# Causal mask inside the maximum instruction on VectorE, and a chain of one-input maxima

## The edit

The units of one head whose keys end at the diagonal (16 of the 38 units of a group, 256 in all) no longer get a mask product. VectorE reads them with one instruction that adds the mask, now 512 columns wide with zeros ahead of the triangle, and takes the maximum; it writes the sum back to the bank. The units of two heads keep the mask product. `pm` has a new layout that also holds the negated maxima, and the three small instructions become reductions with one input. TensorE's turn reads `pm`.

```diff
--- before.py
+++ after.py
@@ -407,8 +407,11 @@
 
 UNITS = max_units()
 NU = len(UNITS)
+MASKED = [m for m, (heads, ((i, k0, keys, _), *more)) in enumerate(UNITS)
+          if len(heads) == 1 and k0 + keys == (i + 1) * P]
 HALF = NU // 4 * 2
 NBK = 3
+LOWEST = -3.0e38
 
 
 def unit_keys(m):
@@ -455,8 +458,7 @@
         for g in range(1, NSL):
             add_slot(slots, s, g)
         qg, kg, vg, loaded = slots["q"], slots["k"], slots["v"], slots["loaded"]
-        pm = s.sb("pm", [P, 2, TB + TC, GH])
-        nh = s.sb("nh", [P, GH, 2, TB], F32R)
+        pm = s.sb("pm", [P, 2, 2, GH, 2 * TB])
         mt = s.sb("mt", [GH * 2 * TB, P], F32R)
         ot = s.sb("ot", [P, CH])
         sums = s.sb("sums", [P, 2, TC, GH, VW])
@@ -641,15 +643,15 @@
                     whole = all(keys == P and k0 == i * P for i, k0, keys, _ in pieces_of)
                     if whole:
                         pe.matmul(out[:, 0:squares * P].rearrange("p (s k) -> p s k", k=P), identb[:],
-                                  future[:].unsqueeze(1).to_broadcast([P, squares, P]), start=True, stop=False)
+                                  future[:, CH - P:CH].unsqueeze(1).to_broadcast([P, squares, P]), start=True, stop=False)
                     for n, (i, k0, keys, h) in enumerate(pieces_of):
-                        diag = k0 + keys == (i + 1) * P and not whole
+                        diag = m not in MASKED and k0 + keys == (i + 1) * P and not whole
                         end = (n + 1) * keys
                         ins = pe.matmul(out[:, end - keys:end], qg[slot][:, h // 2, i * P:(i + 1) * P],
                                         kg[slot][:, h, k0:k0 + keys], start=not whole,
                                         stop=not diag and (not whole or n == squares - 1))
                         if diag:
-                            ins = pe.matmul(out[:, end - P:end], identb[:], future[:], start=False, stop=True)
+                            ins = pe.matmul(out[:, end - P:end], identb[:], future[:, CH - P:CH], start=False, stop=True)
                     return ins
 
                 def max_turn(b, g, half, out):
@@ -658,7 +660,7 @@
                         return pe.nop()
                     pe.wait_ge(nh_done, at(b, g, 1, 1))
                     settle(pe, keep["passed"])
-                    return pe.transpose(out[0:GH * 2 * TB, 0:P], nh[:].rearrange("p h k t -> p (h k t)").bitcast(F32), ident[:])
+                    return pe.transpose(out[0:GH * 2 * TB, 0:P], pm[:, g % 2, 1].rearrange("p h x -> p (h x)"), ident[:])
 
                 def turn_out(b, g, c, out):
 
@@ -790,30 +792,34 @@
                     heads, pieces = UNITS[m]
                     _, _, keys, place = pieces[0]
                     h, src = heads[0], src[:, 0:unit_keys(m)]
+                    place += TC * (place >= TC)
+                    if m in MASKED:
+                        return dve.tensor_tensor_reduce(src, src, future[:, CH - keys:CH], 1.0, LOWEST, ALU.add, ALU.max,
+                                                        pm[:, g % 2, 0, h, place:place + 1])
                     if len(pieces) > 1:
-                        return dve.tensor_reduce(pm[:, g % 2, 0:TB + 1:TB, h:h + 3:2],
+                        return dve.tensor_reduce(pm[:, g % 2, 0, h:h + 3:2, 0:TB + TC + 1:TB + TC].rearrange("p h s -> p s h"),
                                                  src.rearrange("p (s h k) -> p s h k", h=2, k=keys), AX.X, ALU.max)
                     if len(heads) > 1:
-                        return dve.tensor_reduce(pm[:, g % 2, place, h:h + 3:2],
+                        return dve.tensor_reduce(pm[:, g % 2, 0, h:h + 3:2, place],
                                                  src.rearrange("p (h k) -> p h k", k=keys), AX.X, ALU.max)
-                    return dve.tensor_reduce(pm[:, g % 2, place, h:h + 1], src, AX.X, ALU.max)
+                    return dve.tensor_reduce(pm[:, g % 2, 0, h, place:place + 1], src, AX.X, ALU.max)
 
                 def negate(b, g, n, at_b, stage):
 
-                    q = pm[:, g % 2]
+                    top, high, low = pm[:, g % 2, 0], pm[:, g % 2, 1, :, 0:TB], pm[:, g % 2, 1, :, TB:2 * TB]
                     if stage == 0:
                         for i in range(n - NBK, n):
                             dve.wait_ge(bank_read[i % NBK], turns(at_b, i) + 1)
-                        dve.tensor_tensor(q[:, TC:TB], q[:, TC:TB], q[:, TB:TB + TC], ALU.max).then_inc(pm_done, 1)
+                        dve.tensor_reduce(top[:, :, TC:TB], top[:, :, TB:2 * TB].rearrange("p h (k t) -> p h t k", k=2), AX.X,
+                                          ALU.max).then_inc(pm_done, 1)
                     elif stage == 1:
                         dve.wait_ge(pm_done, at(b, g, 1, 1))
-                        dve.tensor_scalar(nh[:, :, 0].rearrange("p h t -> p t h"), q[:, 0:TB], -1.0, None, ALU.mult
+                        dve.tensor_reduce(high.bitcast(F32R), top[:, :, 0:TB].unsqueeze(3), AX.X, ALU.max, negate=True
                                           ).then_inc(nh_hi, 1)
                     else:
                         dve.wait_ge(nh_hi, at(b, g, 1, 1))
-                        first_part, rest = (nh[:, :, k].rearrange("p h t -> p t h") for k in range(2))
-                        dve.scalar_tensor_tensor(rest, q[:, 0:TB], -1.0, first_part, ALU.mult, ALU.subtract
-                                                 ).then_inc(nh_done, 1)
+                        pair = pm[:, g % 2, :, :, 0:TB].rearrange("p k h t -> p h t k")
+                        dve.tensor_reduce(low, pair, AX.X, ALU.add, negate=True).then_inc(nh_done, 1)
 
                 def job(b, g, what, n):
                     kind, more, m = what
@@ -1578,7 +1584,7 @@
         s = Store(nc, ctx, "keep")
         keep = {"ident": s.sb("ident", [P, P]), "passed": s.sem("passed"),
                 "stored": [s.sem(f"stored{u}") for u in range(2)],
-                "identb": s.sb("identb", [P, P], BF16), "future": s.sb("future", [P, P], BF16)}
+                "identb": s.sb("identb", [P, P], BF16), "future": s.sb("future", [P, CH], BF16)}
 
         keep["y"] = s.sb("y", [P, B * NG + 1, TB, GH * HS])
         with ExitStack() as inner:
@@ -1608,7 +1614,7 @@
     from concourse.bass_utils import run_bass_kernel_spmd
 
     w = {k.replace("L0_attn_", "").replace("L0_ffn_", ""): np.asarray(a) for k, a in inputs.items()}
-    future = np.triu(np.full((P, P), -1e30, np.float32), 1)
+    future = np.concatenate([np.zeros((P, CH - P), np.float32), np.triu(np.full((P, P), -1e30, np.float32), 1)], axis=1)
     arrays = {
         "x": w["x"].reshape(N, C),
         "wz": np.concatenate([w["W_dq"].T, w["W_dkv"].T], axis=1),
```

## What the kernel has to compute

```python
# attention, per batch of 4 (T = 1024 tokens, 16 heads, latent of 64), on the layer-normed x
k_eff = (W_dq.T @ W_uq.T @ W_uk).reshape(nh, hs, kvl)
v_eff = (W_uv.T @ W_o.T).reshape(kvl, nh, hs).transpose(1, 0, 2)
c_kv = x @ W_dkv.T
q = (x @ W_dq.T @ W_uq.T).reshape(B, T, nh, hs).transpose(0, 2, 1, 3)
q_lat = jnp.einsum('bhtd,hdl->bhtl', q, k_eff)
attn = jnp.einsum('bhtl,bsl->bhts', q_lat, c_kv) / math.sqrt(hs)
causal_mask = jnp.triu(jnp.ones((T, T), bool), k=1)
attn = jnp.where(causal_mask[None, None], -jnp.inf, attn)
attn = jax.nn.softmax(attn, axis=-1)
ctx = jnp.einsum('bhts,bsl->bhtl', attn, c_kv)
y = jnp.einsum('bhtl,hld->bhtd', ctx, v_eff).transpose(0, 2, 1, 3).reshape(B, T, C)
# around it
x = x + _layernorm(attention(_layernorm(x)))
x = x + _layernorm(ffn(_layernorm(x)))   # 8 experts, each token goes to its best 2
```

## Where the time went without the edit

| | |
|---|---|
| measured time, median of 3 runs | 1334.06 us (1333.12 to 1334.69) |
| profiled execution: time, span | 1331.86 us, 1330.2 us |
| busy over the span: PE, DVE, ACT, POOL | 1081.4, 858.6, 641.7, 582.8 us |
| busy in 300 to 450 us (attention): PE, DVE, ACT, POOL | 145.03, 119.66, 90.66, 85.97 us |
| granted TensorE clock in 300 to 450 us | 1.00 |

### One profiled run, no edit

How to read it: one execution, slowest core, us unless ns; L and a number is a source line. 1 busy time by engine, 2 the same in 40 slices (tenths; PEclk the granted TensorE clock), 3 DMA queues, 4 the chain that set the end, 5 groups by cost and what they waited for, 6 DMA issues and landing times. The chain is left out here.

```text
span 1330.2 us, 24867 instructions
## 1 busy us (share of the span) xinstructions
PE 1081.4 (81%) x7713; PEld 821.8 (62%) x7713; DVE 858.6 (65%) x2044; ACT 641.7 (48%) x1111; POOL 582.8 (44%) x675
## 2 busy tenths in 40 slices
PE   5966799999999999999834330799999999999900
PEld 2533555555555555555414330799999999999900
DVE  6726677777777777777238750466555566555567
ACT  2630255666666666655735440344444444444533
POOL 4204155555555555555745775122222232222237
PEclk9987799999999999999975555899999999999955
DMA  4998657676776667752235133414414324231173
GB/s 145 373 283 148 100 135 158 148 155 142 161 155 154 151 147 159 154 128 97 97 131 208 64 124 111 175 40 179 179 49 169 137 81 178 74 147 45 48 260 126
DMA packets 94609, 189.92 MB, mean 143 GB/s; under 512 B 28372, under 2 KB 59364, under 8 KB 86276
## 3 DMA queue, kind: packets, MB, share of 16 engines
q1 hardware_dynamic: 83584, 163.09, 44.2%
q0 software_dynamic: 7680, 22.09, 4.9%
q10 hardware_dynamic: 3272, 3.84, 2.2%
HBM read 109.44 MB, written 79.02 MB: 142 GB/s over the span
## 5 line engine op out<-in xcount | busy, mean ns | idle before, releaser
L770 ACT ACTIVATE att_pt<-att_ps_s 128x1024 f32<-128x1024 f32 (+3 forms) x384 | 296.3, 814 | 209.4 <-PE att_ps_s L685 204.8
L799 DVE TENSOR_REDUCE att_pm<-att_ps_m 128x1 f32<-128x512 f32 (+1 forms) x512 | 306.3, 650 | 90.6 <-PE att_ps_m L652 64.0
L1506 ACT ACTIVATE moe_hf<-moe_ps_h,moe_b 128x256 f32<-128x256 f32 x288 | 136.7, 475 | 222.6 <-PE moe_ps_h L1462 216.4
L648 PE MATMUL att_ps_m<-att_k,att_q 128*128 128x512 f32 (+3 forms) x576 | 187.7, 392 | 11.3 <-DVE att_pm L794 10.0
L593 POOL TENSOR_SCALAR_AFFINE_SELECT att_pt<-att_pt 128x512 f32<-128x512 f32 x128 | 81.3, 636 | 203.8 <-ACT att_pt L770 203.8
L685 PE MATMUL att_ps_s<-att_q,att_k 128*128 128x512 f32 (+3 forms) x576 | 164.4, 375 | 5.4 <-ACT att_pt L770 5.1
L1415 POOL DMA_INDIRECT ys<-moe_o,moe_home x72 | 73.9, 1027 | 186.6 <-DVE moe_o L1545 173.7
L1539 DVE TENSOR_TENSOR moe_hTl<-moe_hf,moe_hTh 128x256 fp32r<-128x256 f32 x288 | 123.9, 430 | 9.9
L648 PEld LDWEIGHTS att_ps_m<-att_k,att_q 128*128 128x128 f32 x576 | 105.8, 197 | 37.9 <-issue 11.9
L685 PEld LDWEIGHTS att_ps_s<-att_q,att_k 128*128 128x128 f32 x576 | 90.6, 190 | 51.8 <-issue 28.9
L583 POOL TENSOR_TENSOR att_rec<-att_sums,att_minus 128x16 f32<-128x16 f32 x33 | 95.9, 2906 | 55.8 <-ACT att_sums L756 55.8
(11 more groups left out here) (198 smaller groups left out, 2580.3 us busy)
## 6 DMA issues: line engine op xcount, KB each, us to landing
att_raw<-in_w SPq DMA_DIRECT2D x16, 1024.0 KB, 6.2
ws<-att_raw_hi SPq DMA_DIRECT2D x16, 1024.0 KB, 3.9
ws<-att_raw SPq DMA_DIRECT2D x16, 1024.0 KB, 5.8
moe_rows<-xs SPq DMA_DIRECT2D x38, 258.0 KB
att_q<-qs SPq DMA_DIRECT2D x66, 128.0 KB
att_k<-ks SPq DMA_DIRECT2D x66, 128.0 KB
weights_w_0h<-ws SPq DMA_DIRECT2D x8, 1024.0 KB
weights_w_0l<-ws SPq DMA_DIRECT2D x8, 1024.0 KB
```

The source lines that it names most:

```text
L648: ins = pe.matmul(out[:, end - keys:end], qg[slot][:, h // 2, i * P:(i + 1) * P], kg[slot][:, h, k0:k0 + keys], start=not whole, stop=not ...
L770: act.activation(pt[:, blk % NPT, 2 * p:2 * p + 2, off:CH], ps_s[k % 2][:, :, off:CH], ACT.Exp, scale=HS ** -0.5).then_inc(ex_done, 1)
L799: return dve.tensor_reduce(pm[:, g % 2, place, h:h + 1], src, AX.X, ALU.max)
L1506: act.activation(hf[:, f % NHB], ps_h[f % NHB][:], ACT.Relu, bias=b1[r][:, f:f + 1]).then_inc(hf_done, 1)
```

## Measured

The edit saved 1.7% of the run time.

The changed kernel takes 1310.33 us (1308.51 to 1311.3, 4 runs); beside it the kernel before took 1333.59 us. The ratio is 0.9828, 95% interval 0.9815 to 0.984: 23 us faster, at about one and three quarters per cent. That lies in the forecast range of 1277 to 1322 us and 12 us above the forecast time of 1298 us; the forecast gain was 36 us.

What follows compares the result with a forecast made beforehand. The prediction took TensorE to bound attention, held by VectorE at the head of each head group. From 1334 us it took 20 for mask products and 18 for the chain, added 2 for masked maxima: 1298 us, range 1277 to 1322 us.

Steps and rivals of the forecast that it cites:

- chain of three small instructions: VectorE in attention: about 3.6 us per group go, 57 us in all; only what holds TensorE counts, 18 us.
- two-input and copying forms wait for GpSimd: VectorE's old chain in attention: maximum 2.11 us, negation 1.82 us beside GpSimd; the same maximum takes 0.165 us without it.
- What of it counted: TensorE at the head of each of 16 head groups: held by VectorE's chain, taken as 1.1 us per group, 18 us.
- 0.7 us that was read as shown outright: TensorE's hold per head group, read from the profile; the bank waits that follow may double it.
- The masked maximum: VectorE in attention: 256 two-input maxima cost 50 to 100 ns more each, 13 to 26 us; perhaps 2 us on the path.
- The strongest rival: VectorE in attention: masked maximum waits for GpSimd, half a microsecond each, adding 130 us; kernel about 1350 us; slower given 0.10.
- a mask product's slot on TensorE: Attention: 256 products removed, slot between 0.05 and 0.19 us, so 13 to 49 us, 30 likeliest, 20 us kept.
- waits for banks: TensorE in attention: a third of the 30 us from removed mask products lost again to these waits, leaving 20 us.
- TensorE sets the pace: Attention, 300 to 450 us: TensorE busy 145.0 of 150 us, VectorE 119.7, so TensorE is the bound.

## Afterwards

### Why the prediction was right, and which term missed

**The cause.** The 23 us come from attention, and some 16 of them from the chain of three small instructions on VectorE. With the new chain alone, all mask products left on TensorE, the kernel took 1316.8 us against 1333.1 us; with the mask of 256 maxima moved from TensorE to VectorE alone it took 1327.3 us. The parts add up to 22.2 us.

**Why the chain was slow.** The prediction said that its two-input and copying forms wait for GpSimd and that one-input reductions don't. That was right. In the kernel before, GpSimd splits the experts' weights just when the chain runs, in 15 of the 16 groups. VectorE's timeline of the kernel before:

```profile
302.04 2.11 DVE L807 TENSOR_TENSOR att_pm<-att_pm 128x16 f32<-128x16 f32 x1
304.08 0.68 DVE L794 TENSOR_REDUCE att_pm<-att_ps_m 128x4 f32<-128x512 f32 x1
304.68 1.81 DVE L810 TENSOR_SCALAR att_nh<-att_pm 128x32 fp32r<-128x32 f32 x1
```

GpSimd's timeline of the same kernel and time:

```profile
301.74 4.69 POOL L605 TENSOR_TENSOR att_raw<-att_raw,att_raw_hi 128x1024 fp32r<-128x1024 f32 x2
```

GpSimd's two instructions end at about 304.1 and 306.43 us, and the two waiting links of the chain end at 304.15 and 306.49 us: each sat until the running GpSimd instruction was over. The maximum from the score bank between them took its usual 0.68 us. With the old instructions kept and only GpSimd's split held back until the chain is done, the links took 167 and 186 ns and the kernel 1319.3 us. The Trainium skill has this in the page "SBUF — State Buffer", section "Who interferes with whom": VectorE and GpSimd share a pair of ports; an instruction of VectorE with two SBUF inputs contends for it with one of GpSimd that reads SBUF, a `tensor_scalar` in a two-port mode contends with GpSimd too, and `tensor_reduce` on trn2 never does. The trace agrees: 2.11 us for the two-input link, and 179 and 177 ns for the reductions under the same GpSimd work. That the `tensor_scalar` here ran in a two-port mode is inferred from its 1.81 us.

**What of it counted.** VectorE lost 3.6 us per group, but only what held TensorE was worth time. The prediction took 1.1 us per group, 18 us; TensorE's timelines show 1.1 us per group (3.57 us with the old chain against 2.46 us with the new one for the same work), and the chain alone gave 16.3 us. This term was right. Its 1.1 us was a guess above the 0.7 us that was read as shown outright, and that reading was low: it took the waits of one group of products alone, while all of TensorE's waits there come to 12.7 us over 14 groups, 0.9 us each.

**The masked maximum.** The prediction allowed 50 to 100 ns of VectorE time each and 2 us on the path. It costs 0.05 us each (0.65 us from start to start against 0.60), and 2.3 to 2.8 us on the path: the kernel that had neither mask product nor masked maximum for these 256 took 1308.0 us, the changed one 1310.3 us, and with the mask products left in the masked maximum took it from 1316.8 to 1319.6 us. It is two instructions, 722 and 142 ns, but they overlap. The strongest rival, that it waits for GpSimd as the old chain did, is out: over all 256 the main instruction took between 555 and 735 ns. VectorE's timeline of the changed kernel has one of 384 columns:

```profile
298.49 0.56 DVE L797 CUSTOM_DVE_ANT_0 att_ps_m<-att_ps_m,keep_future 128x384 f32<-128x384 f32 x1
```

It ran beside the same subtraction of GpSimd for which the old chain waited:

```profile
295.75 4.72 POOL L607 TENSOR_TENSOR att_raw<-att_raw,att_raw_hi 128x1024 fp32r<-128x1024 f32 x2
```

The trace has 14 such cases, of 555 to 556 ns each. The masked maximum has one input in PSUM and only one in SBUF.

**The term that was mis-sized.** The prediction put a mask product's slot on TensorE, the time by which it delays the next product, at 0.12 us, from its columns and "the 191 ns fp32 weight load behind it, which so short a product can't hide", and expected 30 us, 20 of them kept. The load did not show. With the new chain in both kernels, four mask products lengthened a stretch of the same work by 0.24 us (2.03 us against 1.79), 0.06 us each, which makes 15 us for all 256, an estimate from one stretch. In the same timeline a product of 512 columns delays the next by 0.23 us (302.43 to 302.66 us) at the full granted clock (1.00, 2.4 GHz), so a quarter of its columns comes to 0.06 us: the slot was about its columns, and no 191 ns load fits beside them. The Trainium skill's page "TensorE: Matmul & The Clock Gate", section "Back-to-back issue gap", gives 134 cycles for an isolated product of 128 columns at that clock, 56 ns, and about 81 ns for each in a sustained stream of weight loads and products; the 0.06 us of this stretch agree with the first figure and not with the second. Putting the 256 products back cost 8.8 to 9.3 us (1310.3 to 1319.6 us with the masked maximum, 1308.0 to 1316.8 us without it), so about two fifths of the slots was lost again, where the prediction lost a third. It put that loss down to waits for banks. Between 150 and 620 us such waits of TensorE's weight loads did grow, from 7.2 to 17.9 us, but those for ScalarE's exponentials grew more, from 5.5 to 19.7 us; how the loss is shared between the two isn't shown. What was kept is 11 us less than the 20 us forecast, and 1298 plus 11 is 1309 us, near the 1310.3 us measured.

**What bounds the kernel.** "TensorE sets the pace" was read from 145.0 us busy of 150. That is too strong a reading: the ends of matmuls are modelled, and their durations cover gaps (a mask product shows 230 ns for a slot of 60). With the new chain alone TensorE shows over 149.5 us of 150 and was still not the whole bound, since about two fifths of what was then taken off it did not come back as time.

### What to carry to other kernels

When a tiny VectorE instruction shows ten times the duration it has elsewhere in the same trace, look at what GpSimd runs at that moment: a one-input reduction in its place, or GpSimd's work a few microseconds later, takes the wait away. Price it by the time for which it holds the busiest engine (here 1.1 of 3.6 us per group), measured from one event to the next in the timeline. Price a short matmul by the distance between starts with and without it, not by its recorded duration (230 ns here for a slot of 60 ns), and expect an engine that shows over 99% busy to give back only part of what is taken off it (here 9 of 15 us).

### What the runs showed of the hardware that was not expected

- The fp32 weight load of 191 ns behind a mask product of 128 columns cost no visible time: over a stretch with four such products the slot was 0.06 us on average.
- The masked maximum is two VectorE instructions whose recorded durations add up to 864 ns, and yet the next one starts 0.65 us after the first, 0.05 us later than a plain reduction lets it.
- Starting GpSimd's 7 us split later, with nothing else to gain from it, gave a kernel whose runs spread over 6 us (1311.47 to 1317.72 us), where the changed kernel's spread over 3; the cause is open.
